# Self-attention slot in another order (q, k, v, then the k sums next to the scores), one more slot of lag for the accumulation, and a loop over four heads

**Trace summary.** How to read it: one execution, slowest core, us unless ns; L and a number is a source line. 1 busy time by engine, 2 the same in 40 slices (tenths; PEclk the granted TensorE clock), 3 DMA queues, 4 the chain that set the end, 5 groups by cost and what they waited for, 6 DMA issues and landing times. The chain is left out here.

```text
span 1697.7 us, 54859 instructions
## 1 busy us (share of the span) xinstructions
PE 1529.3 (90%) x20018; PEld 1087.5 (64%) x20018; DVE 1315.3 (77%) x2936; ACT 1367.1 (81%) x4173; POOL 1120.2 (66%) x1022
## 2 busy tenths in 40 slices
PE   6999999999999999999999977789999999738894
PEld 3667776776776767767777754456666666524553
DVE  3877776776776667667777787699999999877996
ACT  5877887887887878878888855699999999877785
POOL 4998887887887888888888755466666666500000
PEclk9999999999999999999999987999999999977997
DMA  6700000000000000000000001110000000000002
GB/s 213 184 15 3 15 15 4 15 15 4 15 15 4 15 16 15 3 16 15 2 15 3 3 2 62 39 50 2 0 0 0 0 0 0 0 1 0 0 0 99
DMA packets 27081, 37.07 MB, mean 22 GB/s; under 512 B 8288, under 2 KB 19872, under 8 KB 26848
## 3 DMA queue, kind: packets, MB, share of 16 engines
q1 hardware_dynamic: 26848, 33.99, 6.4%
HBM read 29.79 MB, written 4.19 MB: 20 GB/s over the span
## 5 line engine op out<-in xcount | busy, mean ns | idle before, releaser
L349 ACT ACTIVATE probs<-scores,ntop 128x64 f32<-128x64 f32 x512 | 171.7, 337 | 81.5 <-DVE ntop L421 81.5
L473 POOL TENSOR_TENSOR y_sql<-y_sq 128x512 bf16<-128x512 f32 x128 | 133.3, 1041 | 153.6 <-ACT y_sq L361 153.5
L448 DVE SCALAR_TENSOR_TENSOR X<-projP,r,X 128x256 f32<-128x256 f32 x512 | 211.2, 474 | 5.8 <-PE projP L255 5.8
L201 PE MATMUL qkssP<-xT,W 128*128 128x512 bf16 x768 | 189.2, 383 | 28.6 <-issue 15.0
L291 PE MATMUL svP<-W,xT 128*128 128x128 bf16 x3072 | 194.1, 220 | 0.0
L405 DVE SCALAR_TENSOR_TENSOR mean_sq<-qyssP,eps_qy 128x8 f32<-128x8 f32 (+1 forms) x130 | 21.5, 166 | 214.9 <-issue 169.1
L201 PE MATMUL kP<-xT,W 128*128 128x512 bf16 x768 | 187.8, 381 | 0.0
L255 PE MATMUL projP<-W,y 128*128 128x256 bf16 x1024 | 179.1, 277 | 0.7 <-POOL yl L473 0.6
L291 PEld LDWEIGHTS svP<-W,xT 128*128 128x128 bf16 x3072 | 172.1, 98 | 6.8 <-issue 0.2
L936 ACT ACTIVATE x_probs<-x_scores,x_ntop 128x64 f32<-128x64 f32 x512 | 170.0, 336 | 7.4 <-DVE x_ntop L978 7.4
L473 POOL TENSOR_TENSOR q_sql<-q_sq 128x512 bf16<-128x512 f32 x128 | 133.3, 1042 | 24.3 <-ACT q_sq L315 24.3
(11 more groups left out here) (185 smaller groups left out, 4876.8 us busy)
## 6 DMA issues: line engine op xcount, KB each, us to landing
w_stage<-in_wqkvp SPq DMA_DIRECT2D x16, 512.0 KB, 3.5
x_stage<-in_xT SPq DMA_DIRECT2D x8, 512.0 KB, 4.0
X<-in_x SPq DMA_DIRECT2D x1, 4096.0 KB, 16.6
x_stage<-in_ctxT SPq DMA_DIRECT2D x8, 512.0 KB, 3.7
out<-X SPq DMA_DIRECT2D x8, 512.0 KB, 5.6
okv<-in_L_xattn_W_o SPq DMA_DIRECT2D x1, 2048.0 KB, 11.9
okv<-in_wgT SPq DMA_DIRECT2D x1, 1024.0 KB, 4.9
okv<-in_wuT SPq DMA_DIRECT2D x1, 1024.0 KB, 7.1
```

What stands on the lines that cost most here:

```text
L201: last = nc.tensor.matmul(dst[:, :], weight(parity, u, i, c), xT[:, z, c, tok], start=(c == 0 and k == 0), stop=(c == CC - 1 and k == 2))
L349: last = nc.scalar.activation(probs[:, b, :], scores[:, b, :], ACT.Exp, bias=ntop[:, b:b + 1], accum_out=total[:, b:b + 1])
L448: last = nc.vector.scalar_tensor_tensor(acc, projP[:, b * C:(b + 1) * C], r[:, PB + b:PB + b + 1], acc, ALU.mult, ALU.add)
L473: return nc.gpsimd.tensor_tensor(dst[:, :], src[:, :], high(src, slice(None), 0, TILE), ALU.subtract)
```

**Old kernel.**

| | us |
|---|---|
| time, median of 3 | 1702.72 (1700.52 to 1703.05) |
| the profiled execution's own time | 1700.38 |
| its span | 1697.7 |
| TensorE (PE) busy | 1529.3 (90%) |
| ScalarE (ACT) busy | 1367.1 (81%) |
| VectorE (DVE) busy | 1315.3 (77%) |
| GpSimd (POOL) busy | 1120.2 (66%) |

**Task.**

```python
# x: 64 x 64 x 256, 16 heads of 128
q = rmsnorm((x @ Wq).reshape(B, T, H, D), q_rms_w)
k = rmsnorm((x @ Wk).reshape(B, T, H, D), k_rms_w)
v = (x @ Wv).reshape(B, T, H, D)
scores = jnp.einsum('bthd,bshd->bhts', q, k) * scale + bias[None]   # bias grows with the distance
scores = jnp.where(causal[None, None], scores, -jnp.inf)
attn = jax.nn.softmax(scores, axis=-1)
y = rmsnorm(jnp.einsum('bhts,bshd->bhtd', attn, v), subln_w)
y = y.transpose(0, 2, 1, 3).reshape(B, T, H * D)
x = layernorm(x + y @ Wproj)
```

**Modification.** TensorE's slot was: q, k, sums of y², scores, transposes, output projection, sums of q², sums of k², probs·v, v. It is now: q, k, v, sums of y², transposes, output projection, sums of q², sums of k², scores, probs·v. The scaling, bias and maximum of a tile's scores move to the next slot on VectorE, the exponentials with them, and everything behind them (the accumulation into X) by one slot, so that VectorE now has 5 lags. On ScalarE the exponentials stand between the square of q and the square of k. rk gets two buffers, v and vl four. The conversion of a head's weights is done in two halves in two slots. Four heads (32 slots) make one trip of the loop.

```diff
--- before.py
+++ after.py
@@ -115,9 +115,9 @@
     q_sql, k_sql, y_sql = sb("q_sql", [P, TILE], BF16), sb("k_sql", [P, TILE], BF16), sb("y_sql", [P, TILE], BF16)
     q, ql = sb("q", [P, 2, TILE], F32), sb("ql", [P, 2, TILE], BF16)
     kh, kl = sb("k_hi", [P, 2, TILE], BF16), sb("k_lo", [P, 2, TILE], BF16)
-    rk = sb("rk", [P, HT], F32)
+    rk = sb("rk", [P, 2, HT], F32)
     y, yl = sb("y", [P, TILE], F32), sb("yl", [P, TILE], BF16)
-    v, vl = sb("v", [P, 2, TILE], F32), sb("vl", [P, 2, TILE], BF16)
+    v, vl = sb("v", [P, 4, TILE], F32), sb("vl", [P, 4, TILE], BF16)
     scores, probs = sb("scores", [P, PB, T], F32), sb("probs", [P, PB, T], F32)
     pth, ptl = sb("pth", [P, HT], BF16), sb("ptl", [P, HT], BF16)
     ntop, total = sb("ntop", [P, PB], F32), sb("total", [P, PB], F32)
@@ -143,7 +143,10 @@
     s_bias, s_top, s_exp, s_eps, s_acc = (sem("a_" + n) for n in ("bias", "top", "exp", "eps", "acc"))
 
     MASK_AT = NT - 1
-    STEPS = 2 * NT
+    W_AT = (4, 5)
+    WP = WCOLS // len(W_AT)
+    HL = 4
+    STEPS = HL * NT
 
     def weight(parity, z, i, c):
 
@@ -151,8 +154,8 @@
 
     def next_head(g, j):
 
-        last = isinstance(g, int) and 2 * g + j // NT + 1 == H
-        return 2 * g + j // NT + 1 if j % NT == 4 and not last else None
+        last = isinstance(g, int) and HL * g + j // NT + 1 == H
+        return HL * g + j // NT + 1 if j % NT in W_AT and not last else None
 
     with nc.Block() as block:
...
@@ -211,35 +214,30 @@
                 return last
 
             def slot(g, j, n, has):
-                t, parity = j % NT, j // NT
+                t, parity = j % NT, j // NT % 2
                 tok = slice(t * TILE, (t + 1) * TILE)
                 if has(0):
                     if isinstance(n, int) and n == t:
                         wait(pe, s_xlo, t + 1)
                     if t == 0:
-                        wait(pe, s_wlo, 2 * g + parity + 1)
+                        wait(pe, s_wlo, 2 * (HL * g + j // NT + 1))
                     wait(pe, s_qe, n)
                     wait(pe, s_kln, n)
                     project(qkssP, 0, parity, tok).then_inc(s_q, 1)
                     wait(pe, s_kl, n)
                     project(kP, 1, parity, tok).then_inc(s_k, 1)
+                    wait(pe, s_bias, n - 1)
+                    for b in range(PB):
+                        for c in range(CC):
+                            for i, (u, z) in enumerate(PASSES):
+                                last = nc.tensor.matmul(svP[:, b * D:(b + 1) * D],
+                                                        xT[:, u, c, t * TILE + b * P:t * TILE + (b + 1) * P], weight(parity, z, 2, c),
+                                                        start=(c == 0 and i == 0), stop=(c == CC - 1 and i == 2))
+                    last.then_inc(s_v, 1)
                 if has(3):
                     wait(pe, s_ysql, n - 2)
                     wait(pe, s_mean, n - 1)
                     row_square_sums(PB, y_sq, y_sql).then_inc(s_yss, 1)
-                if has(1):
-                    s = (j - 1) % 2
-                    wait(pe, s_ql, n)
-                    wait(pe, s_kl, n)
-                    wait(pe, s_ve, n)
-                    q_parts, k_parts = (high_of(q, s), ql[:, s, :]), (kh[:, s, :], kl[:, s, :])
-                    for i in range(PB):
-                        for k, (u, z) in enumerate(PASSES):
-                            for p in range(2):
-                                own = slice(p * HT + i * T, p * HT + (i + 1) * T)
-                                last = nc.tensor.matmul(svP[p * T:(p + 1) * T, i * T:(i + 1) * T], q_parts[u][:, own], k_parts[z][:, own],
-                                                        start=(k == 0), stop=(k == 2))
-                    last.then_inc(s_s, 1)
                 if has(2):
                     wait(pe, s_exp, n - 1)
                     wait(pe, s_ye, n - 2)
...
@@ -267,8 +265,22 @@
                             last = nc.tensor.matmul(qkssP[p * T:(p + 1) * T, 0:HT], ones[:, :], k_sql[:, cols] if z else high(k_sq, slice(None), cols.start, cols.stop),
                                                     start=(z == 0), stop=(z == 1))
                     last.then_inc(s_kss, 1)
+                if has(1):
+                    s = (j - 1) % 2
+                    wait(pe, s_ql, n)
+                    wait(pe, s_kl, n)
+                    wait(pe, s_ve, n + 1 if has(0) else n)
+                    wait(pe, s_bias, n - 1)
+                    q_parts, k_parts = (high_of(q, s), ql[:, s, :]), (kh[:, s, :], kl[:, s, :])
+                    for i in range(PB):
+                        for k, (u, z) in enumerate(PASSES):
+                            for p in range(2):
+                                own = slice(p * HT + i * T, p * HT + (i + 1) * T)
+                                last = nc.tensor.matmul(svP[p * T:(p + 1) * T, i * T:(i + 1) * T], q_parts[u][:, own], k_parts[z][:, own],
+                                                        start=(k == 0), stop=(k == 2))
+                    last.then_inc(s_s, 1)
                 if has(2):
-                    s = j % 2
+                    s = (j - 2) % 4
                     wait(pe, s_ptl, n - 1)
                     wait(pe, s_vl, n - 1)
                     p_parts = (pth, ptl)
...
@@ -283,19 +295,10 @@
                                     last = nc.tensor.matmul(pyP[:, half * TILE + col.start:half * TILE + col.stop], v_part, p_parts[z][rows, col],
                                                             start=(k == 0), stop=(k == 2))
                     last.then_inc(s_y, 1)
-                if has(0):
-                    wait(pe, s_bias, n)
-                    for b in range(PB):
-                        for c in range(CC):
-                            for i, (u, z) in enumerate(PASSES):
-                                last = nc.tensor.matmul(svP[:, b * D:(b + 1) * D],
-                                                        xT[:, u, c, t * TILE + b * P:t * TILE + (b + 1) * P], weight(parity, z, 2, c),
-                                                        start=(c == 0 and i == 0), stop=(c == CC - 1 and i == 2))
-                    last.then_inc(s_v, 1)
 
             pe.wait_ge(s_init, 1)
             pe.wait_ge(s_const, 4 * 16)
-            slots(pe, slot, H // 2, STEPS, peel_last=True)
+            slots(pe, slot, H // HL, STEPS, peel_last=True)
 
         @block.scalar
         def _(act):
...
@@ -303,71 +306,72 @@
                 act.wait_ge(s_xld[i % 2], 16 * (i // 2 + 1))
                 nc.scalar.activation(xT[:, 0, :, i * TILE:(i + 1) * TILE], x_stage[:, i % 2], ACT.Copy).then_inc(s_xhi, 1)
 
-            def high_w(h, parity):
-                wait(act, s_wsc, h + 1)
-                nc.scalar.activation(W[:, parity, 0, :], w_stage[:, :], ACT.Copy).then_inc(s_whi, 1)
+            def high_w(h, parity, part_):
+                cols = slice(part_ * WP, (part_ + 1) * WP)
+                if part_ == 0:
+                    wait(act, s_wsc, h + 1)
+                nc.scalar.activation(W[:, parity, 0, cols], w_stage[:, cols], ACT.Copy).then_inc(s_whi, 1)
 
             def slot(g, j, n, has):
+                if has(3):
+                    wait(act, s_y, n - 2)
+                    wait(act, s_yss, n - 3)
+                    by_pair = pyP[:, :].rearrange("d (e x) -> d e x", e=2)[:, :, 0:HT].rearrange("d e (m n) -> d m e n", m=PB // 2)
+                    nc.scalar.activation(y_sq[:, :].rearrange("d (m e n) -> d m e n", m=PB // 2, e=2), by_pair, ACT.Square).then_inc(s_ysq, 1)
+                    wait(act, s_proj, n - 3)
+                    nc.scalar.activation(y[:, :].rearrange("d (m e n) -> d m e n", m=PB // 2, e=2), by_pair, ACT.Copy).then_inc(s_ye, 1)
                 if has(0):
                     wait(act, s_q, n + 1)
                     wait(act, s_qss, n)
                     by_half = qkssP[:, :].rearrange("d (p i t) -> d p i t", p=2, i=PB)
                     nc.scalar.activation(q_sq[:, :].rearrange("d (i p t) -> d p i t", p=2, i=PB), by_half, ACT.Square).then_inc(s_qsq, 1)
-                    wait(act, s_s, n - 1)
-                    nc.scalar.activation(q[:, j % 2, :], qkssP[:, :], ACT.Copy).then_inc(s_qe, 1)
+                    if isinstance(n, int) and n == j and j + 1 < NT:
+                        high_x(j + 1)
+                if has(2):
+                    wait(act, s_top, n - 1)
+                    wait(act, s_pt, n - 2)
+                    wait(act, s_eps, n - 2)
+                    for b in range(PB):
+                        last = nc.scalar.activation(probs[:, b, :], scores[:, b, :], ACT.Exp, bias=ntop[:, b:b + 1], accum_out=total[:, b:b + 1])
+                    last.then_inc(s_exp, 1)
+                if has(0):
                     wait(act, s_k, n + 1)
                     wait(act, s_kss, n)
                     nc.scalar.activation(k_sq[:, :], kP[:, :], ACT.Square).then_inc(s_ksq, 1)
+                    wait(act, s_s, n - 1)
```

(167 more changed lines are left out.)

**Predicted.** The prediction took TensorE to bound the self-attention. It summed 1702.7 - 37 (slots) - 12 (back-edges) + 2 (tail) to about 1661 us, as it stated, range 1643 to 1687.

**Outcome.** The edit saved 2.6% of the run time.

The kernel with the change takes 1656.87 us (median of 4 runs, 1654.13 to 1660.49) against 1701.62 us (1699.29 to 1703.05) for the kernel before, measured beside it: 44.75 us less, ratio 0.974 with a 95% interval of 0.9716 to 0.9763. The profiled execution itself took 1654.13 us, its span is 1652.3 us.

A forecast was written before the change was run, and what follows sets the result against it.

The forecast's parts named there:

- The sum: Whole kernel: 1702.7 - 37 - 12 + 2, given as about 1661 us.
- 0.3 us a slot, 37 us in all: TensorE's self-attention slot: 0.3 us less in each of some 125 slots, 37 us.
- Two thirds of it is the wait for ptl, because the scores come in between, one third a tile switch: TensorE, k sums to probs·v: scores in between end the ptl wait, about 0.2 us; one column-tile switch saved, about 0.1.
- 12 us from four back-edges of 3.0 us: TensorE at the loop's back-edges: five become one with 32 slots a trip, 4 x 3.0 = 12 us gone.
- 2 us for the extra tail slot: End of the self-attention: the accumulation's extra slot of lag adds a short tail slot, about 2 us.
- A new chain from rk over the slot's edge through the exponentials to the k sums, 6.3 us, fits: Across the slot's edge: rk, scaling, exponentials, square of k, k sums take 6.3 us, which fits in 7.15.
- GpSimd fitted too: GpSimd in each slot: six times 1.04, 6.3 us, fits with less room, as the weights come on top.
- The slower side: ScalarE's exponentials make the low part of the squared k late: ScalarE: exponentials 1 us later than summed make TensorE wait 0.4 us a slot beyond savings, about 1740 us; slower 0.08.

**Why the prediction was right, and which of its steps were not.**

The forecast was 1661 us (1643 to 1687), faster; 1656.87 us was measured, for 1701.62 us. **The main cause of the gain is that TensorE, which bounds the self-attention, needs 0.30 us less in each slot (7.46 to 7.16 us) for the same matmuls: 0.22 us because its groups of matmuls have other neighbours (the scores, which use column tiles, stand beside the k sums, which use them too, and no longer between two groups that use the whole array), and 0.08 us because it no longer waits for ptl, the low part of the transposed softmax weights.** With the new order alone, on the old loop over two heads, the slot had its full 0.30 us and the kernel took 1677.06 us for 1699.85; with the loop over four heads alone it took 1686.71 us. The two together gave 44.75 us, more than 22.8 + 13.1 = 35.9, for a reason given below.

- *The sum.* Its terms, 1702.7 - 37 - 12 + 2, give 1655.7 us and not the 1661 us that was forecast. That either lies so near the measured time is in part luck: the slots gave 32.7 us for 37 and the back-edges 9.6 for 12, but the tail cost nothing for 2, and some 3 us came from the start and from the stages behind, where nothing was foreseen.
- *0.3 us a slot, 37 us in all.* The slot was right to the hundredth. The part from slot 16 on gave 33.9 us, and slots 124 to 127 1.4. Slots 0 to 16 were not shorter but 2.6 us longer. There the new order on the loop over two heads took 133.2 us, like the changed kernel's 133.5 and unlike the 130.9 before, so the new order does it; which wait makes it wasn't isolated.
- *Two thirds of it is the wait for ptl, because the scores come in between, one third a tile switch.* The total held, the split and the reason for the wait's end didn't. When the scores were put behind probs.v, so that nothing stood in between, TensorE didn't wait for ptl either: the step from the k sums to probs.v was 0.35 us for 0.43. So the wait had cost only 0.08 us, though the weight load was shown idle for 0.29 us. It went because VectorE makes ptl sooner: 0.03 us after its input pth is ready, where it used to come 0.60 us after it, behind the maximum of the scores. The other 0.22 us go with the neighbours. Of them 0.13 us hang on the scores' place between the k sums and probs.v (the slot was 7.29 us without it); the rest came with the scores' leaving their old place between the sums of y squared and the transposes. When the scores were put ahead of the sums of q squared instead, 0.22 us came back, in part on other steps. No run changed the kind of tiles and nothing else, so that the kind is what counts in a neighbour is read from the pattern and not isolated. The Trainium skill says under TensorEngine Tiling (Array Packing), Key Properties, that a change of tiling mode drains TensorE; the traces fit this, with 0.35 us for the k sums ahead of row-tiled probs.v and 0.25 ahead of column-tiled scores, but show the longer step and not the drain.
- *12 us from four back-edges of 3.0 us.* The excess fell by 9.6 us, from 15.7 to 6.1, but the step failed in its assumption that a back-edge costs 3.0 us whatever the body. With five back-edges of 16 slots the excess was 15.7 us in the old order and 26.7 in the new; with one of 32 slots it was 5.3 and 6.1. So the longer loop takes away 10.4 us of it in the old order and 20.6 in the new, and the kernel got 13.1 and 20.2 us faster by it. That is where the order and the loop help each other by 9 us: the longer loop pays for what the new order makes dearer. What makes a back-edge dear is the time behind it. The kernel before had 2.8 to 3.2 us of idle time there and came back at a granted clock of 1.00, with a q step of 1.29 us. All nine back-edges of the other kernels (the order alone, the loop alone, both, and both with the scores in two other places) had 3.3 to 4.0 us and then q at a granted clock of 0.50, with a q step of 2.1 to 2.5 us; in two of the nine the clock fell only when q had begun. The Trainium skill says under TensorE: Matmul & The Clock Gate, Part 1: The HAM clock gate, that TensorE's clock is gated to 1.2 GHz after idle time; the changed kernel's trace agrees, with 0.74 granted in the idle stretch and 0.50 behind it. The Trainium skill says under Runtime: NRT & Kernel Launch, Instruction fetch mechanics, that a taken branch out of the fetched pages stalls the engine on a fetch. The traces show the stall (2.8 to 4.0 us in which the engine waits for no other engine), and at each of the 14 back-edges of the six traces three transfers of the queues of kind "instruction", one of 16 KB and two of 8 KB, begin between 0.1 us before the idle time and 0.9 us into it. That TensorE waited for them isn't shown. Why the stall is longer in the new order is open too; the last step's length (probs.v, 0.46 us, for v, 1.35 us) can't be all of it, as the old order on the longer loop had 3.5 us.
- *2 us for the extra tail slot.* From the last k matmul to the next stage it was 30.1 us for 30.3: nothing.
- *A new chain from rk over the slot's edge through the exponentials to the k sums, 6.3 us, fits.* It fits, but it doesn't exist in that form: with its second buffer, rk is read a whole slot after it is made, so the chain starts at the scores. GpSimd fitted too, with 106.75 us busy in 120.
- *The slower side: ScalarE's exponentials make the low part of the squared k late.* They don't. It was ready 0.96 us before the k sums (median; 0.54 before), and TensorE's waits for it were 1.3 us in total. In 26 of the 108 slots, though, it was ready only 0.05 us before. The real danger was elsewhere and wasn't seen: v, 1.35 us of matmuls, used to stand between the k sums and the next q, and the change took it away. ScalarE must read the k sums out of the buffer that q writes next in the time left. With the scores moved out of that place as well, TensorE waited 0.20 us for it in 105 slots, and the kernel took 1703.93 us: as slow as before. In the changed kernel the q weights load 0.26 us after that read ends, of which some 0.15 us can be spared. It was hardly more before, 0.31 us, because ScalarE then did its exponentials ahead of the read; the change took both away.

**What to carry to other kernels.**

On an engine that is full, look at the steps' own lengths and not only at its waits: group matmuls of one tile shape, and compare each step's length as its neighbours change. A wait shown at the weight loads can cost less than its length: here 0.29 us of it was worth 0.08. When work is moved out from between two users of one buffer, count whether what is left in between still covers the reader's time; in this kernel one move of 0.48 us of work decided between 1657 and 1704 us. And price a loop's back-edge by the time until TensorE is at full clock again, in the order that the loop will have.

**What the runs showed of the hardware that was not expected.**

- A stall at a back-edge can cost 1.3 to 1.8 times its own length. The kernel before came back at full clock from 2.8 to 3.2 us of idle time at all five of its back-edges; at all nine of the other kernels' (one to five each, 3.3 to 4.0 us idle) the clock fell to its lower level, at seven before q and at two after q's first matmuls, with a q step of 2.1 to 2.5 us for 1.29, and an excess of 5.4 us on average, 6.1 in the changed kernel.
- The length of a step goes with the kinds of tiles on both sides: k sums (column tiles) followed by scores (column tiles) 0.25 us, by probs.v (row tiles) 0.35; sums of squares (whole array) followed by column tiles 0.27, whether scores or k sums, by the transposes (whole array) 0.20; the output projection (whole array) followed by scores 1.40, by sums of q squared (whole array) 1.31.
- The releaser in the trace can name an engine that was long done: 0.20 us of idle weight loading was put down to ptl, which had ended 0.21 us before.
